# A feature-major bank turned to rows: from TensorE transposes to 32x32 blocks on VectorE

**Profiler page.** The page is one execution under the profiler, slowest core; times in us unless marked ns, Lnnn a source line. Parts: engine busy times, 40 slices in busy tenths (PEclk is TensorE's granted clock), DMA queues, the critical chain, the costliest instruction groups (busy, mean ns, idle before and its releaser), DMA issues.

```text
span 409.7 us, 5182 instructions
## 1 busy us (share of the span) xinstructions
PE 401.8 (98%) x1781; PEld 331.4 (81%) x1781; DVE 257.3 (63%) x410; ACT 202.2 (49%) x247; POOL 15.0 (4%) x24
## 2 busy tenths in 40 slices
PE   7999999999999999999999999999999999999994
PEld 5888888888888888888888888888888888888883
DVE  3988776368563876619666296644866368663364
ACT  4875654456444554446443464435654355344122
POOL 1005300000000000000000000000000000000000
PEclk9999999999999999999999999999999999999998
DMA  7998685238543485435844268441864438641000
GB/s 268 392 412 317 213 282 176 104 117 315 160 156 105 164 294 174 154 102 175 288 132 154 95 224 262 154 154 51 289 206 156 142 100 289 201 154 51 2 26 26
DMA packets 23033, 74.12 MB, mean 181 GB/s; under 512 B 2608, under 2 KB 4016, under 8 KB 23024
## 3 DMA queue, kind: packets, MB, share of 16 engines
q1 hardware_dynamic: 21744, 71.51, 51.3%
q0 software_dynamic: 560, 1.84, 1.2%
q10 hardware_dynamic: 720, 0.66, 0.5%
HBM read 71.90 MB, written 2.10 MB: 181 GB/s over the span
## 4 chain that ended last, share of the span: by engine, by line
PE 96%; DMA 2%; DVE 1%; ACTq 0%; ACT 0%; issue 0%; DVEq 0%
PE acc L317 27%; PE acc L316 27%; PE acc L315 27%; PE mlp L343 2%; PE mlp L342 2%; PE mlp L341 2%; DMA x_in<-x 2%; PE merged L343 1%; PE merged L342 1%; PE merged L341 1%; PE turned L356 1%; PE acc L328 1%; PE acc L331 1%; PE acc L335 1%; PE spare L370 0%; ACTq L210 0%
## 5 line engine op out<-in xcount | busy, mean ns | idle before, releaser
L315 PE MATMUL acc<-a_hi,x_hi 128*128 128x512 f32 x496 | 193.6, 390 | 0.0
L317 PE MATMUL acc<-a_lo,x_hi 128*128 128x512 f32 x496 | 193.1, 389 | 0.0
L316 PE MATMUL acc<-a_hi,x_lo 128*128 128x512 f32 x496 | 193.0, 389 | 0.0
L602 DVE TENSOR_TENSOR a_lo<-a_in,a_hi 128x1024 fp32r<-128x1024 f32 x124 | 151.7, 1237 | 57.1 <-ACT a_hi L463 55.6
L463 ACT CAST a_hi<-a_in 128x1024 fp32r<-128x1024 f32 x124 | 128.0, 1049 | 30.6 <-DMA a_in<-adj_t 29.4
L317 PEld LDWEIGHTS acc<-a_lo,x_hi 128*128 128x128 f32 x496 | 93.1, 188 | 19.4
L316 PEld LDWEIGHTS acc<-a_hi,x_lo 128*128 128x128 f32 x496 | 93.1, 188 | 19.2
L315 PEld LDWEIGHTS acc<-a_hi,x_hi 128*128 128x128 f32 x496 | 93.1, 188 | 19.1
L483 ACT ACTIVATE h<-mlp,params_sb 128x512 f32<-128x512 f32 x44 | 30.4, 691 | 87.6 <-PE mlp L343 87.6
L607 DVE CAST h_hi<-h 128x512 fp32r<-128x512 f32 x59 | 25.1, 426 | 59.9 <-ACT h L483 52.9
L611 DVE TENSOR_TENSOR h_lo<-h,h_hi 128x512 fp32r<-128x512 f32 x59 | 40.9, 693 | 2.0
(11 more groups left out here) (78 smaller groups left out, 169.1 us busy)
## 6 DMA issues: line engine op xcount, KB each, us to landing
a_in<-adj_t SPq DMA_DIRECT2D x124, 512.0 KB, 4.0
a_in<-adj_t SPq DMA_DIRECT2D x8, 256.0 KB, 5.8
out<-normed POOLq DMA_DIRECT2D x7, 256.0 KB, 3.9
x_sb<-x SPq DMA_DIRECT2D x6, 256.0 KB, 5.9
x_in<-x SPq DMA_DIRECT2D x6, 256.0 KB, 5.7
w_in<-wts SPq DMA_DIRECT2D x1, 512.0 KB, 6.9
x_sb<-x ACTq DMA_DIRECT2D x2, 128.0 KB, 4.6
x_in<-x ACTq DMA_DIRECT2D x2, 128.0 KB, 5.3
```

The source lines that it names most:

```text
L315: nc.tensor.matmul(acc[b][:, :], xh, ah, start=(t == 0), stop=False)
L316: nc.tensor.matmul(acc[b][:, :], xl, ah, start=False, stop=False)
L317: last = nc.tensor.matmul(acc[b][:, :], xh, al, start=False, stop=(t == T - 1))
L602: nc.vector.tensor_tensor(a_lo[:, s, :], a_in[:, g % LOADS, :], a_hi[:, s, :].bitcast(F32), ALU.subtract).then_inc(a_lo_ready, 1)
```

**Timings so far.**

| what | value |
|---|---|
| time, median of 3 (lowest to highest) | 411.02 us (410.86 to 411.31) |
| the profiled execution: its own time / its span | 411.39 us / 409.7 us |
| TensorE busy | 401.8 us, 98% of the span |
| VectorE busy | 257.3 us, 63% |
| ScalarE busy | 202.2 us, 49% |
| one conversion of a group to `a_hi` on ScalarE / one subtraction to `a_lo` on VectorE | 1.05 us / 1.24 us |
| add of `turned` and `x`, 128x512, on VectorE | 0.69 us |
| one `y<-turned` of 128x128 on ScalarE in the tail | 0.36 us |

**Task.**

```python
def conv(x, a, eps, W, b):              # three layers of 128x128
    ax = a @ x
    h = ax + (1.0 + eps[0]) * ax
    for i in range(3):
        h = relu(h @ W[i].T + b[i])
    return h
merged = concatenate((conv(x, adj, eps1, W1, b1), conv(x2, adj, eps2, W2, b2)), axis=1)
y = x + merged @ Wm.T + bm
out = (y - mean(y)) / sqrt(var(y) + 1e-5)   # along each row of 128
```

**Change tried.**

`merged` is taken by ScalarE in 16 pieces, 8 at step 12 and 8 at step 13: the piece of partition quadrant d and column block r goes to partition quadrant r and column block d of `merged_sb`. VectorE then transposes all 32x32 blocks of `merged_sb` in one instruction at step 13, and its normalisation moves one step later. TensorE's `turn` is gone.

```diff
+        def blocks(tile, quadrant, k):
+            return tile[quadrant * QUAD:(quadrant + 1) * QUAD, :].rearrange(
+                "p (t k a) -> p t k a", t=TILES, k=P // QUAD)[:, :, k, :]
...
-            def turn(m):
-                pe.wait_ge(merged_ready, m + 1)
-                for j in range(TILES):
-                    last = nc.tensor.transpose(turned[:, j * P:(j + 1) * P], merged_sb[:, j * P:(j + 1) * P],
-                                               ident[:, :])
-                last.then_inc(rows_done, 1)
...
-                if s == 11:
-                    turn(m)
...
-            pe.wait_ge(y_ready, LAST)
+            pe.wait_ge(merged_ready, LAST * (P // QUAD) ** 2)
...
-            def take_merged(m):
+            def take_merged(m, quadrants):
                 act.wait_ge(merge_done, m + 1)
-                nc.scalar.activation(merged_sb[:, :], merged[:, :], ACT.Identity,
-                                     bias=bm_sb[:, 0:1]).then_inc(merged_ready, 1)
+                for r in quadrants:
+                    for d in range(P // QUAD):
+                        nc.scalar.activation(blocks(merged_sb, r, d), blocks(merged, d, r), ACT.Identity,
+                                             bias=bm_sb[d * QUAD:(d + 1) * QUAD, 0:1]).then_inc(merged_ready, 1)
...
-                if g == 12:
-                    take_merged(m)
+                if g in (12, 13):
+                    take_merged(m, (0, 1) if g == 12 else (2, 3))
...
+            def turn(m):
+                dve.wait_ge(merged_ready, (m + 1) * (P // QUAD) ** 2)
+                nc.vector.transpose(turned_sb[:, :], merged_sb[:, :]).then_inc(turned_ready, 1)
             def residual(m):
-                dve.wait_ge(rows_done, m + 1)
-                nc.vector.tensor_tensor(y[:, :], turned[:, :], x1_sb[:, bass.ds(m * COLS, COLS)],
+                dve.wait_ge(turned_ready, m + 1)
+                nc.vector.tensor_tensor(y[:, :], turned_sb[:, :], x1_sb[:, bass.ds(m * COLS, COLS)],
...
                 if step == 0:
+                    turn(m)
+                elif step == 1:
                     residual(m)
...
-                elif step == 1:
+                elif step == 2:
                     for j in range(TILES):
                         variance(j)
...
-                if g >= NORM_STEP:
-                    norm_step(m, g - NORM_STEP)
+                if g >= TURN_STEP:
+                    norm_step(m, g - TURN_STEP)
+                if g == GROUPS - 1:
+                    norm_step(m, GROUPS - TURN_STEP)
```

More of the change, by code:

```diff
@@ L39 @@
 BY_SLOT = 4
-NORM_STEP = 13
+TURN_STEP = 13
+QUAD = 32
 EARLY = (4, 2, 0)
@@ L105, in build @@
         y = sb("y", [P, COLS])
+        turned_sb = sb("turned_sb", [P, COLS])
         normed = sb("normed", [P, COLS])
@@ L174, in build @@
         merged_ready = sem("merged_ready")
-        rows_done = sem("rows_done")
+        turned_ready = sem("turned_ready")
         y_ready = sem("y_ready")
@@ L428, in _ @@
             pe.wait_ge(w_lo_ready, 1)
-            pe.wait_ge(ident_ready, 1)
             pe.wait_ge(resid_lo_ready, 1)
@@ L535, in mlp_step @@
                     take_layer((g - 6) % 2, m, (g - 6) // 2)
-                if g == 12:
-                    take_merged(m)
-                if g == NORM_STEP + 2:
+                if g in (12, 13):
+                    take_merged(m, (0, 1) if g == 12 else (2, 3))
+                if g == TURN_STEP + 2:
                     deviation(m)
@@ L563, in _ @@
                 a_high(LAST, g)
-                if g < NORM_STEP:
+                if g <= TURN_STEP:
                     mlp_step(LAST - 1, g)
@@ L731, in _ @@
                 a_low(LAST, g)
-                if g < NORM_STEP:
+                if g <= TURN_STEP:
                     mlp_step(LAST - 1, g)
             split_h(0, LAST, 0)
-            norm_step(LAST - 1, 0)
             norm_step(LAST - 1, 1)
+            norm_step(LAST - 1, 2)
             split_h(0, LAST, 1)
-            norm_step(LAST - 1, 2)
+            norm_step(LAST - 1, 3)
             split_h(0, LAST, 2)
```

**Outcome.** Slower: a run takes 3.1% more time than it did.

The changed kernel takes 423.86 us (median of 4, 423.35 to 424.01) against 410.94 us of the kernel before (4 runs): ratio 1.0312, 95% interval 1.0296 to 1.0327, slower by 12.9 us. The profiled execution has a span of 422.3 us, 12.6 more than before.

What follows compares the result with a forecast made beforehand. TensorE, busy for 98% of the span, was taken to bound the kernel. From 411.02 us, 3.15 for seven turns came off and 0.85 for one wait was added: 408.7 us, range 407.6 to 411.2.

Steps and rivals of the forecast that it cites:

- the term for the spacing of the pieces: ScalarE's take of merged: pieces of 0.36 us follow at 0.27 us, so 16 take about 4.3 us instead of 0.69.
- What TensorE is spared: TensorE's turn, four transposes per chunk: removing it saves 0.45 us each, 3.15 us for seven.
- VectorE's transpose: One 128x512 transpose added on VectorE, estimated at 0.7 us from its add of that size, 0.69.
- That group 15 just fits, without a wait,: Loop chunk, step 14: VectorE's queue ends near 89.6, TensorE wants group 15 at 90.0, so no wait.
- The way to the slower side: Pieces following at 0.36 us: six loop chunks wait about 1.1 us each, the last 2.3; 416.8 us; slower given 0.13.
- The last chunk: Step 14 begins at 383.9 but group 15 arrives at about 384.75: TensorE waits 0.85 us, once.

**Why the prediction was wrong.**

- **Main cause of the result.** ScalarE's 16 pieces follow each other at 0.384 us, not overlapping, because each neighbour works on another quadrant of 32 partitions. Eight of them take 3.05 us, so the last adjacency groups of a chunk (13 to 15 of 16), queued behind them, reach TensorE late, and TensorE, which bounds the kernel, waits twice per chunk, 0.20 and 1.41 us in the first loop chunk. Sixteen pieces of a form that overlaps, in the same number, place and size per partition, took 408.60 us; one take in place of them took 407.82; the change takes 423.86.
- **The step that failed** is the term for the spacing of the pieces: two takes of 128 elements per partition had taken 0.63 us, 0.36 each, so the pieces were put at 0.27 us and 16 of them at 4.3. The size per piece was right (0.36). The spacing was read from a pair on all 128 partitions. With the quadrant changing, eight pieces took 3.05 us; with 128 partitions, or with 32 partitions always of one quadrant, they followed at 0.25, and so did pieces that always read one quadrant and write another. The Trainium skill, "ScalarE: Activation LUTs", section "What ACT_TABLE_LOAD costs", states that back-to-back ACTIVATEs overlap by about 93 ns. The traces agree where the partitions stay the same (0.36 less 0.25 to 0.27, so 0.09 to 0.11 us), and show no overlap where they change; there the measurement decides.
- **What TensorE is spared** was nearly right: the turn, its four transposes, was put at 0.45 us per chunk, 3.15 us in all. With the pieces replaced by one take a loop chunk fell from 49.44 to 48.96 us, so by 0.48, and the time by 3.1 us (410.89 to 407.82).
- **VectorE's transpose** was put at 0.7 us and took 0.71, and it cost nothing by itself: with one take in place of the pieces no loop chunk waited.
- **That group 15 just fits, without a wait,** was a margin of 0.4 us (ready at 89.6, wanted by TensorE at 90.0) on a spacing that was off by 0.11 us sixteen times, 1.8 us. With overlapping pieces it did fit, and the forecast of 408.7 us met a measured 408.60. With the real spacing group 15 came at 91.64. The wait for group 13, at step 12, was outside the forecast, which looked at groups 14 and 15 alone.
- **The way to the slower side** that the prediction named, pieces that follow at 0.36 us rather than 0.27, was the right one, and its price too small: 416.8 us. It counted one wait of 1.1 us per loop chunk. The traces show a loop chunk longer by 1.44 us although the turn's 0.48 are gone, so 1.92 us lost per chunk: 1.41 at step 14, 0.20 at step 12, and the rest in the matmuls that restart behind each wait.
- **The last chunk** was given one wait of 0.85 us. With overlapping pieces it was 0.61. After the change 2.41 came, and in the profiled execution the granted clock then stood at 0.50 for some 3 us. With the order of the pieces swapped (the quadrant read in the outer loop) a wait of 2.43 us passed without that fall, and the end lay 36.2 us behind the last take instead of 37.8: some 1.6 us of the loss, not in every execution. Of the four executions of that order two took 421.7 to 421.8 us at a mean granted clock of 0.996, and two 423.7 to 424.2 at 0.992 to 0.994, as all four of the change did (423.4 to 424.0). Why the clock falls in some and not in others stays open.
- **VectorE's order** shared in the loss without making one by itself. With the residual and the statistics moved behind the subtraction of group 15 and the slow pieces left in, the kernel took 413.03 us, 10.8 less than the change. The change had put those 1.55 us between groups 14 and 15, where the late pieces made them count; with one take in place of the pieces the same order made no loop chunk wait.

The sum of the profiled spans: six loop chunks longer by 1.44 us are 8.6, the part behind the last take is longer by 4.1, and the first take comes 0.07 us earlier, together 12.6.

**What to carry to other kernels.**

Take the spacing of small ScalarE instructions from neighbours that change the same thing from one to the next, not from a pair of the same size: here a change of partition quadrant cost 0.13 us per instruction (0.384 against 0.25). Work moved off the bounding engine is free only while what is queued behind it still arrives in time; compare that arrival with the bounding engine's need step by step, and do not rely on a margin of 0.4 us behind 16 instructions: here an error of 0.11 us in each came to 1.8. Where a margin is so thin, also ask what else of the same queue can stand behind the late item rather than in front of it.

**What the runs showed of the hardware.**

- ScalarE's takes of 128 elements per partition started 0.25 us apart on the same partitions and 0.37 to 0.385 us apart when the quadrant of 32 partitions changed from one to the next, whether that was the quadrant read, the one written, or both. Reading one quadrant and writing another cost nothing while both stayed the same: eight such pieces in 2.11 us.
- The number of partitions did not matter to the overlap, where they begin did: a conversion of 128 partitions behind a piece that read and wrote quadrant 0 overlapped it (it began at 380.32 where the piece ended at 379.32 + 1.09 = 380.41), and behind a piece that wrote quadrant 1 it did not (it began at 81.87, the piece ended at 80.75 + 1.09 = 81.84).
- 32 partitions cost as much as 128: a 32x128 piece took 0.36 us, a 128x128 one 0.37. In sixteen overlapping 128x128 pieces, eight on either side of a conversion, the record of one grew from 0.37 to 0.47 us, while their starts stayed 0.25 apart.
- VectorE transposed all 32x32 blocks of a 128x512 float32 tile in 0.71 us, about as long as an add of that size (0.69).
- After a wait the following one of TensorE's matmuls started 0.33 to 0.34 us behind the first rather than 0.227, and the next few at 0.23 to 0.24.
